# Two-block diffusion transformer on one core: loads in parts on SyncE, 22 identity products, new instruction orders

**Trace summary.** How to read it: one execution, slowest core, us unless ns; L and a number is a source line. 1 busy time by engine, 2 the same in 40 slices (tenths; PEclk the granted TensorE clock), 3 DMA queues, 4 the chain that set the end, 5 groups by cost and what they waited for, 6 DMA issues and landing times.

```text
span 398.8 us, 12581 instructions
## 1 busy us (share of the span) xinstructions
PE 375.4 (94%) x5142; PEld 266.7 (67%) x5142; DVE 303.9 (76%) x809; ACT 255.0 (64%) x513; POOL 100.9 (25%) x120
## 2 busy tenths in 40 slices
PE   7889989998989999999999998999998989999996
PEld 4565757656767776557755566776785767786766
DVE  5989788986579898775899876999698776864402
ACT  1455863585466876968945597359764967498542
POOL 6840011060013210105351151334140340021230
PEclk9698999997799999999999999999999999999999
DMA  7660224513040431001331024501331304000002
GB/s 237 208 218 3 82 89 166 187 59 120 5 160 6 159 105 57 2 16 55 113 130 36 4 103 136 180 16 54 110 107 57 132 32 159 7 6 1 2 2 105
DMA packets 18488, 34.13 MB, mean 86 GB/s; under 512 B 2599, under 2 KB 7335, under 8 KB 18183
## 3 DMA queue, kind: packets, MB, share of 16 engines
q1 hardware_dynamic: 17112, 29.17, 20.7%
...
## 4 chain that ended last, share of the span: by engine, by line
PE 80%; DVE 8%; ACT 4%; issue 4%; DMA 2%; SPq 1%; POOL 0%; ACTq 0%; DVEq 0%; POOLq 0%
PE ps_ao L1043 15%; PE ps_misc L985 11%; PE ps_misc L1011 9%; PE ps_misc L1014 9%; PE ps_misc L1071 6%; PE ps_misc L1091 6%; PE ps_misc L917 6%; DVE maxima L658 5%; PE ps_misc L922 5%; PE ps_misc L993 3%; ACT PT L869 3%; PE ps_misc L1053 3%; PE ps_misc L1077 3%; DMA Ks<-Kl 2%; PE ps_misc L1065 1%
## 5 line engine op out<-in xcount | busy, mean ns | idle before, releaser
L658 DVE TENSOR_REDUCE maxima<-ps_misc 128x4 f32<-128x512 f32 (+1 forms) x256 | 153.6, 665 | 26.2 <-PE ps_misc L1011 25.5
L869 ACT ACTIVATE PT<-ps_misc 128x512 f32<-128x512 f32 (+1 forms) x256 | 131.7, 610 | 30.7 <-PE ps_misc L1014 29.5
L1043 PE MATMUL ps_ao<-PT,V 120*18 120x128 f32 (+1 forms) x2048 | 68.6, 279 | 0.1
L1011 PE MATMUL ps_misc<-Ks,Qd 32*128 32x128 f32 (+1 forms) x1024 | 51.0, 290 | 12.1 <-issue 8.4
L1011 PEld LDWEIGHTS ps_misc<-Ks,Qd 32*128 32x128 f32 x1024 | 39.8, 189 | 32.4 <-issue 20.8
L1043 PEld LDWEIGHTS ps_ao<-PT,V 120*18 120x18 f32 (+1 forms) x2048 | 52.3, 99 | 6.7 <-issue 2.1
L720 POOL TENSOR_SCALAR vareps<-mv 128x4 f32<-128x4 f32 (+1 forms) x28 | 6.6, 235 | 192.2 <-DVE mv L562 191.8
L1014 PEld LDWEIGHTS ps_misc<-Qd,Ks 32*128 32x128 f32 (+1 forms) x1024 | 36.1, 185 | 21.1 <-issue 13.7
L1014 PE MATMUL ps_misc<-Qd,Ks 32*128 32x128 f32 (+1 forms) x1024 | 46.4, 286 | 1.7 <-DVE maxima L658 1.0
L985 PE MATMUL ps_misc<-xnT,Wr 128*128 128x512 f32 x72 | 38.5, 652 | 1.6 <-ACT xnT L853 1.6
L853 ACT ACTIVATE xnT<-ps_misc,vec 128x128 f32<-128x128 f32 x80 | 30.2, 462 | 14.8 <-PE ps_misc L922 7.9
...
## 6 DMA issues: line engine op xcount, KB each, us to landing
...
```

Of the source, the lines that this page charges most:

```text
L658: dve.tensor_reduce(maxima[:, h, st.b % HB, c, :], bank(use + c)[:, 0:NG * ns].rearrange("p (n k) -> p n k", n=NG), AX_X, ALU.max, negate= ...
L869: act.activation(PT[0:ns, k % PSLOTS, c, :, :].rearrange("p n t -> p (n t)"), bank(use + c)[0:ns, :], ACT.Exp, scale=SCALE).then_inc(S["pr ...
L1011: ins = pe.matmul(bank(st.use + c)[:, n * ns:(n + 1) * ns], queries, keys, start=True, stop=True)
L1043: last = pe.matmul(ps_ao[32 * c:32 * c + PAIR, block * P:(block + 1) * P], heads[:, at:at + PAIR], PT[0:ns, k % PSLOTS, c, n, :], start=no ...
```

**Old kernel.**

| what | before |
|---|---|
| time, median of two runs | 405.79 us |
| profiled execution, its own time | 400.58 us |
| its span, first to last instruction | 398.8 us |
| granted TensorE clock, mean | 0.974 |
| TensorE busy (matmul) | 375.4 us, 94% |
| VectorE busy | 303.9 us, 76% |
| ScalarE busy | 255.0 us, 64% |
| GpSimd busy | 100.9 us, 25% |

**Reference program.**

```python
# block 0 (biases everywhere)
x = x + gate_a * (attn(modulate(ln(x), shift_a, scale_a)) @ W_proj + b_proj)
x = x + (cross(ln(x) @ W_qc + b_qc, ln(context) @ W_kvc + b_kvc) @ W_cproj + b_cproj)
x = x + gate_m * (gelu_tanh(modulate(ln(x), shift_m, scale_m) @ W_mlp1 + b_mlp1) @ W_mlp2 + b_mlp2)
# block 1: adaln = ln(x) * (1 + gamma(emb)) + beta(emb); q and k are rotated
x = x + attn(rope(q), rope(k), v) @ sa_out_w.T
x = x + cross(rope(adaln2(x) @ q_w.T), rope(context @ k_w.T), context @ v_w.T) @ ca_out_w.T
x = x + gelu(adaln3(x) @ ffn_w1.T + ffn_b1) @ ffn_w2.T + ffn_b2
```

**Modification.** Three things change at once. The transfers that ScalarE issued move to SyncE, and the three large ones are cut: the context in four parts, the turned context in four, and the late weights in four (`mlp0`, `attn2`, `attn3`, `mlp1`), each part with a semaphore of its own; the GpSimd step `rows2` becomes `rows2` and `rows3`. The identity products go from all 32 `norm` steps (two 128-column blocks each) and all 16 `aT` steps (three blocks each) to 22 named steps, of several kinds. All five instruction orders and the list of banks are new.

```diff
-BESIDE = {'norm': 2, 'aT': 3}
-BESIDE_UNITS = 16
+BESIDE = {
+    "xT.0": 3, "xT.1": 1, "xT.2": 1, "xT.3": 1, "mT.0.0": 1, "norm.0.1": 1, "aT.0": 1, "norm.1.1": 1, "aT.1": 1,
+    "o.1": 1, "yT.1": 1, "mT.3.0": 2, "norm.3.1": 2, "aT.3": 1, "norm.8.0": 2, "norm.9.1": 1, "xT.12": 3,
+    "mT.11.0": 1, "mT.12.1": 1, "norm.12.1": 1, "norm.13.0": 1, "aT.13": 2,
+}
+PARTS = {"mlp0": ("w1_0", "q2", "mlp_in0"), "attn2": ("q2", "q3", "attn_in2"),
+         "attn3": ("q3", "w1_1", "attn_in3"), "mlp1": ("w1_1", None, "mlp_in1")}
 ORDER = {
     "pe": """
-        warm.0 mods.0 xT.0 mods.1 k.0 q.0 xT.1 q.1 k.1 v.0 max.0.0 xT.2 max.0.1 v.1 max.0.2 xT.3 max.0.3 q.2 mT.0.0
+        warm.0 mods.0 xT.0 k.0 q.0 xT.1 mods.1 q.1 k.1 max.0.0 v.0 max.0.1 v.1 max.0.2 xT.2 mT.0.0 xT.3 max.0.3 k.2
...
     "sp": """
-        ld.mod1 ld.x2 ld.x3 khmove.0 klmove.0 qhmove.0 qlmove.0 ld.Wb khmove.1 klmove.1 qlmove.1 qhmove.1 mmove.0.0
+        ldc.1 ld.x3 ld.x2 ld.bqk ld.mod1 ldw.mlp0 khmove.0 qhmove.0 klmove.0 qlmove.0 klmove.1 khmove.1 qhmove.1
+        qlmove.1 ldc.0 ldc.3 ldc.2 mmove.0.0 ldw.attn2 ld.Wb ld.rope mmove.0.1 ldt.2 khmove.2 mmove.1.0 qlmove.2
...
+                    elif st.kind == "ldc":
+                        s = int(st.key[0])
+                        sp.dma_start(craw[0:NS_CTX, s, :, :].rearrange("p b f -> p (b f)"),
+                                     ctx_in[:, s * CB * D:(s + 1) * CB * D]).then_inc(S[f"ctx_in{s}"], 16)
+                    elif st.kind == "ldt":
+                        s = int(st.key[0])
+                        sp.dma_start(crawT[:, s, :], ctxT_in[:, s * CB * NS_CTX:(s + 1) * CB * NS_CTX]
+                                     ).then_inc(S[f"ctxT_in{s}"], 16)
+                    elif st.kind == "ldw":
+                        start, end, ready = PARTS[st.key[0]]
+                        load_weights(WCOLS[start][0], W_TOTAL if end is None else WCOLS[end][0], ready)
...
-                    elif st.name == "ld.craw":
-                        act.dma_start(craw[0:NS_CTX, :, :, :].rearrange("p s b f -> p (s b f)"),
-                                      ctx_in).then_inc(S["ctx_in"], 16)
-                    elif st.name == "ld.W2":
-                        act.dma_start(W[:, W_SECOND - W_FIRST:W_TOTAL - W_FIRST],
-                                      weights[:, W_SECOND:W_TOTAL]).then_inc(S["rest_in"], 16)
...
                 def keep_going(st):
-                    n = BESIDE.get(st.kind, 0) if st.f < BESIDE_UNITS else 0
+                    n = BESIDE.get(st.name, 0)
                     if n:
                         pe.matmul(bank(st.use)[:, 0:n * P], ident, ident[:, None, :].to_broadcast([P, n, P]),
                                   start=True, stop=True)
```

More of the change, by code:

```diff
@@ L80 @@
 MODS = 2
+ROPE_ROWS = {2: RW[4:8], 3: RW[8:12]}
 ATTN = [
@@ L102 @@
[L102 to L126, removed]
@@ new lines @@
+        warm.0 mods.0 xT.0 k.0 q.0 xT.1 mods.1 q.1 k.1 max.0.0 v.0 max.0.1 v.1 max.0.2 xT.2 mT.0.0 xT.3 max.0.3 k.2
+        q.2 score.0.0 max.1.0 k.3 mT.0.1 v.2 score.0.1 max.1.1 q.3 score.0.2 value.0.0 mT.1.0 score.0.3 value.0.1
+        max.1.2 max.1.3 value.0.2 value.0.3 score.1.0 norm.0.1 score.1.1 mT.1.1 norm.0.0 value.1.0 max.2.0 cT.0
+        aT.0 score.1.2 max.2.1 value.1.1 score.1.3 norm.1.0 o.0 max.2.2 value.1.2 yT.0 max.2.3 value.1.3 v.4 k.4
+        norm.1.1 mT.2.0 v.3 max.3.0 aT.1 mT.2.1 score.2.0 o.1 max.3.1 value.2.0 score.2.1 yT.1 mT.3.0 xT.4 max.3.2
@@ new lines @@
+        cT.1 q.4 score.2.2 value.2.1 score.2.3 max.3.3 xT.5 k.5 score.3.0 q.5 norm.2.0 mT.3.1 value.2.2 value.2.3
+        score.3.1 norm.2.1 max.4.0 aT.2 v.5 max.4.1 value.3.0 score.3.2 value.3.1 max.4.2 mT.4.0 score.3.3 o.2
+        max.4.3 value.3.2 score.4.0 yT.2 value.3.3 score.4.1 mT.4.1 norm.3.0 norm.3.1 max.5.0 value.4.0 score.4.2
+        aT.3 max.5.1 value.4.1 score.4.3 o.3 max.5.2 mT.5.0 xT.6 value.4.2 max.5.3 q.6 cT.2 yT.3 value.4.3
+        score.5.0 mT.5.1 norm.4.0 norm.4.1 k.6 v.6 aT.4 score.5.1 value.5.0 score.5.2 cT.3 out.4 k.7 xT.7 max.6.0
@@ new lines @@
+        value.5.1 q.7 score.5.3 value.5.2 norm.5.0 xT.m0 max.6.1 value.5.3 max.6.2 h.m0.3 h.m0.2 norm.5.1 h.m0.0
+        max.6.3 mT.6.0 aT.5 v.7 max.7.0 h.m0.1 out.5 score.6.0 h2.m0 mT.6.1 score.6.1 value.6.0 max.7.1 yT.m0 xT.m1
+        value.6.1 score.6.2 h.m1.3 max.7.2 h.m1.0 h.m1.2 h.m1.1 max.7.3 value.6.2 score.6.3 mT.7.0 xT.8 h2.m1 q.8
+        yT.m1 mT.7.1 score.7.0 value.6.3 score.7.1 k.8 norm.6.0 norm.6.1 score.7.2 value.7.0 value.7.1 score.7.3
+        aT.6 v.8 norm.7.0 out.6 xT.9 value.7.2 max.8.0 value.7.3 max.8.1 v.9 norm.7.1 q.9 xT.m2 k.9 aT.7 h.m2.1
@@ new lines @@
+        max.8.2 out.7 h.m2.2 h.m2.0 h.m2.3 max.8.3 h2.m2 mT.8.0 xT.m3 max.9.0 yT.m2 h.m3.3 h.m3.1 max.9.1 mT.8.1
+        h.m3.2 h.m3.0 max.9.2 h2.m3 xT.10 mT.9.0 score.8.0 yT.m3 q.10 k.10 score.8.1 v.10 max.9.3 xT.11 value.8.0
+        score.8.2 value.8.1 score.8.3 mT.9.1 q.11 norm.8.0 score.9.0 value.8.2 score.9.1 k.11 max.10.0 value.8.3
+        score.9.2 norm.8.1 max.10.1 value.9.0 aT.8 max.10.2 value.9.1 score.9.3 norm.9.0 out.8 k.12 max.10.3
+        value.9.2 value.9.3 norm.9.1 max.11.0 v.11 mT.10.0 aT.9 xT.12 max.11.1 mT.10.1 out.9 score.10.0 q.12
@@ new lines @@
+        score.10.1 value.10.0 max.11.2 mT.11.0 value.10.1 score.10.2 k.13 xT.13 max.11.3 value.10.2 score.10.3 q.13
+        norm.10.0 mT.11.1 score.11.0 value.10.3 score.11.1 k.14 norm.10.1 max.12.0 value.11.0 score.11.2 value.11.1
+        max.12.1 aT.10 v.13 max.12.2 mT.12.0 out.10 score.11.3 value.11.2 max.12.3 v.12 value.11.3 score.12.0
+        norm.11.0 norm.11.1 k.15 xT.14 max.13.0 aT.11 value.12.0 max.13.1 mT.12.1 out.11 score.12.1 q.14 score.12.2
+        value.12.1 max.13.2 mT.13.0 v.14 score.12.3 value.12.2 max.13.3 xT.15 norm.12.0 value.12.3 score.13.0
@@ new lines @@
+        mT.13.1 q.15 score.13.1 max.14.0 score.13.2 value.13.0 max.14.1 value.13.1 score.13.3 norm.12.1 max.14.2
+        mT.14.0 value.13.2 max.14.3 value.13.3 score.14.0 norm.13.0 score.14.1 mT.14.1 norm.13.1 v.15 max.15.0
+        aT.12 value.14.0 max.15.1 value.14.1 score.14.2 out.12 max.15.2 mT.15.0 score.14.3 aT.13 max.15.3
+        value.14.2 score.15.0 value.14.3 score.15.1 mT.15.1 out.13 xT.m4 norm.14.1 norm.14.0 value.15.0 score.15.2
+        value.15.1 score.15.3 h.m4.2 aT.14 h.m4.3 xT.m5 out.14 norm.15.0 value.15.2 value.15.3 h.m5.0 norm.15.1
@@ new lines @@
+        h.m4.0 h.m4.1 xT.m6 h.m5.2 aT.15 h.m5.3 h.m6.3 h.m5.1 out.15 h.m6.0 out.m4 h.m6.2 xT.m7 out.m5 h.m6.1
+        h.m7.1 h.m7.3 h.m7.2 h.m7.0 out.m6 out.m7""",
+    "dve": """
+        stats.0 cond ln.0 vec.0 stats.1 stats.2 ln.1 klo.0 qlo.0 stats.3 ln.2 vec.1 qlo.1 klo.1 max.0.0 ln.3
+        max.0.1 max.0.2 max.0.3 qlo.2 klo.2 max.1.0 klo.3 cstats.1 max.1.1 qlo.3 cstats.0 cstats.2 max.1.2 max.1.3
+        cln.0 norm.0.1 norm.0.0 max.2.0 cln.1 max.2.1 norm.1.0 gate.0 max.2.2 upd.0 max.2.3 stats.4 norm.1.1
+        max.3.0 klo.4 ln.4 gate.1 max.3.1 upd.1 stats.5 max.3.2 ln.5 qlo.4 max.3.3 klo.5 cln.2 norm.2.0 cstats.3
+        qlo.5 norm.2.1 max.4.0 max.4.1 max.4.2 gate.2 max.4.3 upd.2 stats.6 norm.3.0 norm.3.1 max.5.0 ln.6 max.5.1
+        gate.3 max.5.2 max.5.3 upd.3 qlo.6 norm.4.0 norm.4.1 stats.7 klo.6 cln.3 ln.7 upd.4 stats.m0 max.6.0 ln.m0
+        qlo.7 klo.7 norm.5.0 max.6.1 max.6.2 norm.5.1 max.6.3 max.7.0 upd.5 stats.m1 gate.m0 ln.m1 max.7.1 upd.m0
+        stats.8 max.7.2 ln.8 max.7.3 gate.m1 q.8 upd.m1 stats.9 k.8 norm.6.0 norm.6.1 ln.9 norm.7.0 upd.6 stats.m2
+        max.8.0 ln.m2 norm.7.1 q.9 max.8.1 k.9 max.8.2 upd.7 stats.m3 max.8.3 ln.m3 gate.m2 max.9.0 upd.m2 stats.10
+        max.9.1 ln.10 max.9.2 gate.m3 upd.m3 stats.11 q.10 k.10 ln.11 max.9.3 q.11 norm.8.0 k.11 max.10.0 norm.8.1
+        max.10.1 max.10.2 norm.9.0 upd.8 stats.12 k.12 max.10.3 norm.9.1 ln.12 max.11.0 max.11.1 upd.9 q.12
@@ L141 @@
         stats.13 max.11.2 ln.13 k.13 max.11.3 q.13 norm.10.0 k.14 norm.10.1 max.12.0 max.12.1 max.12.2 upd.10
[L142 to L145, removed]
+        stats.14 max.12.3 ln.14 norm.11.1 norm.11.0 k.15 max.13.0 max.13.1 upd.11 q.14 stats.15 max.13.2 ln.15
@@ L146 @@
+        max.13.3 norm.12.0 q.15 max.14.0 max.14.1 norm.12.1 max.14.2 max.14.3 norm.13.0 norm.13.1 max.15.0 max.15.1
+        upd.12 max.15.2 stats.m4 max.15.3 ln.m4 upd.13 norm.14.1 norm.14.0 stats.m5 ln.m5 upd.14 stats.m6 ln.m6
+        norm.15.0 norm.15.1 upd.15 stats.m7 ln.m7 upd.m6 upd.m5 upd.m4 upd.m7""",
     "act": """
-        exp0 ld.bqk ld.craw xT.0 khi.0 qhi.0 xT.1 qhi.1 khi.1 v.0 xT.2 v.1 xT.3 mT.0.0 v.2 qhi.2 mT.0.1 khi.2 qhi.3
-        score.0.0 khi.3 score.0.1 score.0.2 mT.1.0 copy.0.0 score.0.3 score.1.0 mT.1.1 copy.0.1 score.1.1 score.1.2
@@ L149 @@
[L149 to L158, removed]
@@ L159 @@
-        khi.12 mT.10.1 score.10.1 qhi.12 mT.11.0 v.11 copy.10.0 score.10.2 xT.13 khi.13 score.10.3 mT.11.1
-        score.11.0 copy.10.1 score.11.1 score.11.2 qhi.13 aT.10 v.13 mT.12.0 copy.11.0 khi.14 score.11.3 v.12
```

(109 more changed lines are left out.)

40 lines of the change are left out of this document (removed).

**Outcome.** The kernel now needs 4.8% less time.

| what | before | after |
|---|---|---|
| time, median | 403.33 us (399.98 to 408.31, 10 runs) | 383.21 us (380.99 to 385.19, 11 runs) |
| ratio to before | 1 | 0.952, 95% interval 0.948 to 0.956 |
| profiled execution, its own time | 400.58 us | 384.90 us |
| span | 398.8 us | 383.1 us |
| TensorE busy, and span less busy | 375.4, 23.4 us | 361.7, 21.4 us |

What follows compares the result with a forecast made beforehand. The prediction took TensorE to bound the kernel, with 80% of the chain of waits. From 405.8 us it took 9 for products and 1 for loads and added 1 for the clock: about 397 us, range 386 to 407.

Steps and rivals of the forecast that it cites:

- TensorE bounds the kernel: Whole kernel: TensorE holds 80% of the chain of waits, and VectorE, the next, 8%.
- the products cost time on it: Identity products at L917: 34.8 us of TensorE, 24 us of it on the chain, costing time wherever real work was ready.
- part of it comes back as waits: Steps behind the removed products, waiting for VectorE or ScalarE: half of the 18 us was estimated to return as waits.
- the clock takes something back: TensorE's clock: more idling in stretches that lose products, perhaps a little won at the start; net loss 1 us.
- faster was the right side: Whole kernel: chance of faster by over 2% 0.52, of within 2% 0.40, of slower by over 2% 0.08.
- 18 us of products leave the chain that ended last: Identity products on the chain: of 24 us, 6 stay by the ratio of 112 to 30 blocks, so 18 us leave.
- half of it comes back as waits: Steps after removed products: half of the 18 us returns as waits for VectorE or ScalarE.
- a gain of 9 us: Identity products: what is left of the 18 us once half has come back as waits.
- The loads add little, about 1 us: Transfers hold 2% of the chain, 8 us, mostly keys; smaller context parts may free the start by about 1 us.
- a net loss of 1 us: TensorE's clock: already 0.66, 0.88 and 0.94 in three stretches; the change was counted to cost 1 us net.

**Why the prediction was wrong.**

**The main cause.** The kernel went from 403.33 to 383.21 us because fewer identity products and new orders (with their banks) work together. With the old orders, 22 products instead of 48 brought 1.0% (interval -0.3 to 2.4%). With the new orders and loads but all 48 products it was also 1.0% (0.4 to 1.5%). Together they brought 4.8% (4.4 to 5.2%).

A difference in clock isn't the reason for this interplay. Executions with nearly equal mean clock (0.964 to 0.966) took 402.88 us before, 397.49 us with the fewer products alone, 399.23 us with the new orders and loads alone, and 384.90 us with all three. At 0.973 to 0.974 it was 400.58 us before, 397.48 us with all but the new orders, and 383.21 us with all: with products, loads and clock alike, the orders are worth 14 us. At equal clock the ratio of the whole change is 0.955 to 0.957, so a small part of the 4.8% can be clock.

Where TensorE's time went, from one profiled execution of each; us. The second column is the time in which only product records ran:

| kernel | products alone | other matmuls | idle | span | of it at half speed |
|---|---|---|---|---|---|
| before | 21.1 | 354.3 | 23.4 | 398.8 | 20.5 |
| old orders and loads, 22 products | 6.5 | 361.4 | 30.8 | 398.7 | 34.1 |
| old orders, new loads, 22 products | 6.3 | 356.6 | 32.7 | 395.6 | 20.5 |
| new orders and loads, 48 products | 20.8 | 355.0 | 17.4 | 393.2 | 17.1 |
| after | 7.1 | 354.5 | 21.4 | 383.1 | 27.3 |

In the old orders and loads 14.6 us of product time left and the span stayed: 7.4 us came back as idle time, and the other matmuls took 7.1 us longer, about half of the 13.6 us that were added at half speed. In the new orders 13.7 us left and 10.1 us of it was gained: 4.0 us came back as idle time. There the other matmuls took no longer, though 10.2 us were added at half speed; that part is not explained. So the waits show a part of the interplay, 3.4 us of 10.0, and the profiles leave the rest to the clock of single executions and to what is not explained.

**What was right.** TensorE bounds the kernel, the products cost time on it, part of it comes back as waits, and the clock takes something back: faster was the right side. In the old orders about half did come back as waits (7.4 of 14.6 us), as was guessed, and the clock took about the other half.

**The step that failed.** The prediction said: 18 us of products leave the chain that ended last, half of it comes back as waits, a gain of 9 us whatever the order; and it gave the loads 1 us and the new orders nothing. The runs showed no such fixed gain. The same removal brought 1.0% (4 us) in the old orders and 3.8% (15 us) in the new ones, and the orders and loads brought 1.0% with all products standing. The missing term is that the order of the steps decides what a removed product is worth. The size was off too: only about 14 us of product time could leave, for the rest overlapped other matmuls. The profile of before had a sign of the missing term: 12.1 us of idle TensorE ahead of the product of queries and keys for the row maxima, 8.4 us of it with no releaser named. In the kernels with the old orders this idle time was 12.1 to 16.5 us, in those with the new ones 6.3 to 11.0 us (6.3 with 48 products, 9.1 after the change). The unnamed part was 8.4 to 10.5 us against 1.0 to 3.4 us.

Why the new orders wait less was only argued, by counting steps. Keys and queries of unit n may move once the last score of unit n-2 has read the slot, and `max.n.0`, the first product of queries and keys of unit n, waits for them. Between the later of that score and the projections of unit n and `max.n.0`, the old TensorE order has 9, 10 and 9 steps for units 2, 3 and 4, the new one 12, 13 and 12; for units 14 and 15 it is 8 and 11 against 10 and 13. For units 5, 10 and 12 there is no difference, and for units 8 and 11 the new order has two and three steps fewer. No run changed this distance alone. The 22 products stood at the same named steps in both orders; whether other steps would have paid more in the old one, no run tested either.

**The loads.** "The loads add little, about 1 us" was wrong for the new orders. With the old loads put back, at the place in ScalarE's list that answers to the old one, the kernel took 0.978 of before instead of 0.952: a transfer of 1,792 KB was issued 0.7 and 0.1 us after two small transfers of maxima, and TensorE waited 6.05 us for them. With that one transfer issued some steps later it took 0.957. With the old orders the new loads may have brought little: 0.985 with them and 22 products, by the fastest executions, and 0.990 without them. The chain of before couldn't show this, because there the weights were issued at 71.8 us, 8 us ahead of the next transfer of maxima at 80.0. It is a cost that the new orders would have met, not one that the old kernel paid.

**The clock.** The prediction counted a net loss of 1 us. In the two profiles the mean fell from 0.974 to 0.964, though the stretch from 40 to 300 us is at 1.00 throughout; what is lost lies at 20 to 40 us, where it averages 0.60, and at 300 to 350 us (0.90). That is 6.8 us more at half speed, by estimate a loss of about 3 us in these two executions. Over many executions no loss shows: the mean clock was 0.964 to 0.978 in all executions after the change, and 0.941 to 0.974 in those of before that the ratios use and whose clock is known. The drop at the start came with a wait: TensorE stood still for 2.27 us, from 17 to 19.25 us, for keys of unit 0 (`Ks<-Kl`), and ran at half speed from 19.1 to 36.2 us. By the update of unit 0 the new kernel was 3.6 us behind. The Trainium skill, page TensorE: Matmul & The Clock Gate, Part 1, says that the array's clock is gated to 1.2 GHz after idleness and returns to 2.4 GHz with activity; the trace agrees with the fall, to 0.50 of full speed from 20 to 30 us, but there TensorE was busy 9.70 of 10 us and the return came only at 36.2 us.
